# One program for the first pass and the layer steps, and the last sequence's output projection in another bank

**Trace summary.** The page is one execution under the profiler, slowest core; times in us unless marked ns, Lnnn a source line. Parts: engine busy times, 40 slices in busy tenths (PEclk is TensorE's granted clock), DMA queues, the critical chain, the costliest instruction groups (busy, mean ns, idle before and its releaser), DMA issues.

```text
span 1373.1 us, 41553 instructions
## 1 busy us (share of the span) xinstructions
PE 1283.3 (93%) x14362; PEld 1036.0 (75%) x14362; DVE 1264.9 (92%) x2438; ACT 928.1 (68%) x1859; POOL 1078.1 (79%) x1235
## 2 busy tenths in 40 slices
PE   4758999999999999999999999999999999999974
PEld 2436788887888888888888788888888888887863
DVE  6759999999999999999999999999999999999962
ACT  4644676667777667766777667666777666667752
POOL 6747788888888888888888888888888888888851
PEclk9879999999999999999999999999999999999997
DMA  7741011011110011101110111111111111111100
GB/s 223 189 100 32 21 29 25 20 25 27 27 27 19 19 27 27 23 19 27 27 29 21 25 40 43 23 35 42 42 42 34 34 42 33 27 40 42 42 17 23
DMA packets 159703, 55.15 MB, mean 40 GB/s; under 512 B 121976, under 2 KB 156834, under 8 KB 159650
## 3 DMA queue, kind: packets, MB, share of 16 engines
q1 hardware_dynamic: 158738, 54.29, 16.7%
q10 hardware_dynamic: 912, 0.17, 0.1%
HBM read 12.49 MB, written 8.39 MB: 15 GB/s over the span
## 4 chain that ended last, share of the span: by engine, by line
PE 74%; DVE 10%; issue 6%; ACT 2%; POOL 1%; DVEq 1%; POOLq 0%; ACTq 0%
PE p_s L1327 7%; PE p_s L1317 6%; PE p_o L1338 5%; PE p_t L1344 4%; PE p_t L1279 4%; PE p_k L1338 4%; DVE rot L1066 4%; PE p_k L1288 3%; PE p_s L1309 3%; PE p_key L1257 2%; PE p_q L1344 2%; PE p_q L1257 2%; PE p_v L1257 2%; PE p_v L1258 2%; PE p_v L1259 2%
## 5 line engine op out<-in xcount | busy, mean ns | idle before, releaser
L815 POOL TENSOR_TENSOR qk_n<-rot 128x1024 f32<-128x1024 f32 x128 | 306.0, 2391 | 9.1 <-DVE rot L1066 8.6
L824 POOL TENSOR_TENSOR qk_n<-qk_n,rn 128x1024 f32<-128x1024 f32 x128 | 244.1, 1907 | 10.0
L832 POOL TENSOR_TENSOR oT_lo<-oT,oT_hi 128x512 fp32r<-128x512 f32 x128 | 164.2, 1284 | 10.6 <-ACT oT_hi L942 10.5
L1097 DVE TENSOR_REDUCE mx<-p_s 128x4 f32<-128x512 f32 x256 | 171.9, 682 | 0.5
L1104 DVE TENSOR_TENSOR below<-p_s,mx 128x512 f32<-128x512 f32 x256 | 169.4, 682 | 1.1
L927 ACT ACTIVATE probs<-p_s 128x512 f32<-128x512 f32 x256 | 146.0, 596 | 30.4 <-PE p_s L1327 24.0
L1066 DVE TENSOR_TENSOR rot<-p_q,turns 128x1024 f32<-128x1024 f32 x128 | 154.8, 1210 | 5.3 <-ACT sq L903 4.5
L1066 DVE TENSOR_TENSOR rot<-p_key,turns 128x1024 f32<-128x1024 f32 x128 | 155.5, 1215 | 1.4 <-POOL qk_n L815 1.3
L1076 DVE TENSOR_REDUCE ss<-sq 128x16 f32<-128x1024 f32 x128 | 155.1, 1212 | 1.0
L1327 PE MATMUL p_s<-ident,below 128*128 128x128 f32 x1024 | 148.4, 272 | 5.0 <-DVE below L1104 4.1
L903 ACT ACTIVATE sq<-p_key 128x512 f32<-128x512 f32 x128 | 77.0, 602 | 99.6 <-PE p_key L1259 53.2
(11 more groups left out here) (188 smaller groups left out, 3807.7 us busy)
## 6 DMA issues: line engine op xcount, KB each, us to landing
v_mix<-v_own SPq DMA_DIRECT2D x224, 128.0 KB, 2.7
u<-in_u SPq DMA_DIRECT2D x16, 256.0 KB, 4.6
xT<-xnT SPq DMA_DIRECT2D x16, 256.0 KB, 4.2
first_sums<-u SPq DMA_DIRECT2D x16, 256.0 KB, 3.7
acc<-first_sums SPq DMA_DIRECT2D x16, 256.0 KB, 3.1
out<-acc SPq DMA_DIRECT2D x16, 256.0 KB, 2.7
wqkv_raw<-in_wqkv SPq DMA_DIRECT2D x2, 768.0 KB, 9.1
w_raw<-in_w SPq DMA_DIRECT2D x2, 341.0 KB, 5.7
```

The source lines that it names most:

```text
L815: nc.gpsimd.tensor_tensor(qk_n[:, r % 2].rearrange("p a (h d) -> p a h d", h=2), rot[:, 0].rearrange("p a (h d) -> p a h d", h=2), rot_swa ...
L824: nc.gpsimd.tensor_tensor(qk_n[:, r % 2], qk_n[:, r % 2], rn[:, r % 2].unsqueeze(2).to_broadcast([P, 2 * HEADS, DH]), ALU.mult).then_inc(q ...
L832: nc.gpsimd.tensor_tensor(oT_lo[:, :, at], oT[:, r % 2], oT_hi[:, :, at].bitcast(F32), ALU.subtract).then_inc(o_lo_ready, 1)
L1097: nc.vector.tensor_reduce(mx[:, g, :], p_s[g][:, :, :], AX.X, ALU.max).then_inc(max_done[g], 1)
```

**Starting point.**

| | us |
|---|---|
| median of 3 runs | 1383.43 |
| lowest, highest | 1377.06, 1383.65 |
| the profiled execution's own time | 1375.13 |
| its span | 1373.1 |

**Reference program.**

```python
def reference(u, dt, A, Bmat, C, D, norm_w, wqkv, q_scale, k_scale, wo, ln_g, ln_b, w1, b1, w2, b2):
    xn = layernorm(u)                       # u: (16, 512, 128) float32
    # a state space pass: rmsnorm, projection to 64 states, a decaying scan over time, projection back
    y = ssm(rmsnorm(xn, norm_w), dt, A, Bmat, C) + D
    x = xn
    for l in range(2):                      # two transformer layers
        h = shift_token(x)
        q, k, v = split(h @ wqkv[l], 3)     # 8 heads of 64, l2norm, scales, rotary with xpos
        o = local_attention(q, k, v)        # windows of 64: own and previous one
        x = x + o @ wo[l]
        h = layernorm(shift_token(x)) * ln_g[l] + ln_b[l]
        a, g = split(h @ w1[l] + b1[l], 2)  # 341 hidden values
        x = x + (a * gelu(g)) @ w2[l] + b2[l]
    return u + y + x
```

**Patch.** The block is made once and shared, so that each engine goes from its part of the first pass into its part of the steps. In place of the meeting, each engine waits at the start of the steps for a list of semaphores (`early_over`), and before step 1 for the rest (`late_over`). Buffers that the first pass still uses at its end are laid behind a spacer, apart from those that the steps write first; the semaphores are kept through both parts. The last pair's sums move to VectorE's part of the steps (`last_sums`), and the constants of the hidden layer move one round ahead. The order inside both projections changes. Piece 31's output projection goes to the bank `p_key`, at the end of step 32 in place of the start of step 33, with its addition. In steps 32 and 33 TensorE gets `idle` matmuls whose result nobody reads, and a table load is left out in step 33.

```diff
@@ build
+        block = ctx.enter_context(nc.Block())
...
-            first_pass(nc, first, i, u_tok, acc_tok, w)
+            done = first_pass(nc, first, block, ctx, i, u_tok, acc_tok, w)
...
-            layer_steps(nc, layers, acc_tok, out_tok, w)
+            layer_steps(nc, layers, block, ctx, done, acc_tok, out_tok, w)
@@ first_pass
+EARLY_PAIRS = 5
+APART = 896
...
+    sb("apart", [P, APART])
+
+    u = sb("u", [P, NB * SEQ])
...
     p_x = [pb(f"p_x{h}", [P, SEQ]) for h in range(2)]
+    p_fold = pb("p_fold", [P, LAYERS, 2, HB])
     p_proj = [pb(f"p_proj{h}", [2 * S, SEQ]) for h in range(2)]
     p_rms = pb("p_rms", [2 * S, SEQ])
     p_y = [pb(f"p_y{h}", [P, SEQ]) for h in range(2)]
-    p_fold = pb("p_fold", [P, LAYERS, 2, HB])
...
+    def early_over(eng):
+
+        for count, signals in ((2, (wqkv_split, w1_split, w2_split)), (1, (wo_split, folded)), (4, (rests_pool,)), (6, (rests_dve, turns_ready)),
+                               (2, (b1_ready,)), (16 * 2 * EARLY_PAIRS, (acc_out[0],)), (2 * PAIR_STEPS, (xn_turned, projected)),
+                               (PAIR_STEPS, (rms_spread, drive_ready, rms_copied))):
+            for signal in signals:
+                eng.wait_ge(signal, count)
+
+    def late_over(eng):
+
+        eng.wait_ge(acc_out[1], 16 * 2 * (PAIR_STEPS - EARLY_PAIRS))
         for h in range(2):
-            sp.wait_ge(xT_in[h], 2 * 16 * PAIR_STEPS // 2)
-        sp.wait_ge(acc_out, 16 * NB)
+            eng.wait_ge(xT_in[h], 2 * 16 * PAIR_STEPS // 2)
+
+    def last_sums():
+        for g in range(2):
+            at = bass.ds((2 * (PAIR_STEPS - 1) + g) * SEQ, SEQ)
+            nc.vector.wait_ge(y_done, 2 * PAIR_STEPS)
+            nc.vector.tensor_tensor(u[:, at], p_y[g][:, :], u[:, at], ALU.add).then_inc(acc_ready, 1)
+
+    def sums_over(eng):
+        eng.wait_ge(acc_ready, NB)
...
-            add_sums(n - 2)
+            if n - 2 < PAIR_STEPS - 1:
+                add_sums(n - 2)
...
             if n == PAIR_STEPS - 1:
                 constants_of_attention()
-        constants_of_hidden()
+                constants_of_hidden()
@@ layer_steps
+    def out_bank(b):
+
+        return p_key if isinstance(b, int) and b == STEPS - 1 else p_v
...
         for s in range(3):
+            if s == 1:
+                late_over(eng)
             step(s, 0)
...
+        early_over(pool)
         run(pool, step)
...
-            if there(s - 2):
+            if there(s - 1) and there(s - 2):
                 act.preload_act_table_set(EXP_TABLES)
...
-        act.wait_ge(zeroed, 6)
+        early_over(act)
         run(act, step)
...
+            if out_bank(b) is p_key:
+                after_step(dve, ffn_done, b - 1)
+            nc.vector.tensor_tensor(h2[0:WIN, 0:SEQ], out_bank(b)[0:WIN, :], xT[0:WIN, columns(b, layer)], ALU.add)
...
-            add_to_x(s - 2, layer)
+            if out_bank(s - 2) is p_v:
+                add_to_x(s - 2, layer)
...
+            if out_bank(s - 1) is p_key:
+                add_to_x(s - 1, layer)
             add_result(s - 2, layer)
...
+        early_over(dve)
         nc.vector.memset(kT[:, :, 0:WIN], 0.0).then_inc(zeroed, 1)
...
+        last_sums()
         dve.wait_ge(zeroed, 6)
         run(dve, step)
...
-            if 0 in pairs:
-                after_tile(pe, o_lo_ready, b, TILES - 1)
-            for c in pairs:
-                nc.tensor.matmul(p_v[:, :], w["wo_lo"][:, layer, c, :], oT_hi[:, c, :], start=(c == 0), stop=False)
-                nc.tensor.matmul(p_v[:, :], w["wo_hi"][:, layer, c, :], oT_lo[:, c, :], start=False, stop=False)
-                last = nc.tensor.matmul(p_v[:, :], w["wo_hi"][:, layer, c, :], oT_hi[:, c, :], start=False, stop=(c == PAIRS - 1))
...
+            after_tile(pe, o_hi_ready, b, TILES - 1)
+            for c in range(PAIRS):
+                nc.tensor.matmul(dst[:, :], w["wo_lo"][:, layer, c, :], oT_hi[:, c, :], start=(c == 0), stop=False)
+                nc.tensor.matmul(dst[:, :], w["wo_hi"][:, layer, c, :], oT_hi[:, c, :], start=False, stop=False)
+            after_tile(pe, o_lo_ready, b, TILES - 1)
+            for c in range(PAIRS):
+                last = nc.tensor.matmul(dst[:, :], w["wo_hi"][:, layer, c, :], oT_lo[:, c, :], start=False, stop=(c == PAIRS - 1))
+            last.then_inc(wo_done, 1)
...
+                after_step(pe, gated_hi_ready[j], b)
+                nc.tensor.matmul(p_v[:, :], w["w2_lo"][r, layer, j, :], gated_hi[j][r], start=(j == 0), stop=False)
+                nc.tensor.matmul(p_v[:, :], w["w2_hi"][r, layer, j, :], gated_hi[j][r], start=False, stop=False)
+            for j in range(HB):
+                r = slice(0, HROWS[j])
                 after_step(pe, gated_lo_ready[j], b)
-                nc.tensor.matmul(p_v[:, :], w["w2_hi"][r, layer, j, :], gated_lo[j][r], start=(j == 0), stop=False)
-                nc.tensor.matmul(p_v[:, :], w["w2_lo"][r, layer, j, :], gated_hi[j][r], start=False, stop=False)
-                last = nc.tensor.matmul(p_v[:, :], w["w2_hi"][r, layer, j, :], gated_hi[j][r], start=False, stop=(j == HB - 1))
+                last = nc.tensor.matmul(p_v[:, :], w["w2_hi"][r, layer, j, :], gated_lo[j][r], start=False, stop=(j == HB - 1))
             last.then_inc(w2_done, 1)
+
+        def idle(s, of, count):
+
+            if not (isinstance(s, int) and s in of):
+                return
+            after_tile(pe, p_ready[0], STEPS - 1, TILES - 1)
+            for _ in range(count):
+                nc.tensor.matmul(p_s[0][:, :, :].rearrange("p j c -> p (j c)"), w["wqkv_hi"][:, 1, 0:P], w["wqkv_hi"][:, 1, 0:512],
+                                 start=True, stop=True)
...
-            project_out(s - 2, layer, (0,))
-            project_out(s - 2, layer, (1, 2, 3))
+            if out_bank(s - 2) is p_v:
+                project_out(s - 2, layer)
...
             turn_h2(s - 2)
+            idle(s, (STEPS + 1,), 16)
...
             turn_hn(s - 2)
+            idle(s, (STEPS + 1,), 5)
...
             hidden(s - 2, layer, 2, 0)
+            idle(s, (STEPS + 1,), 4)
...
+            if isinstance(s, int) and s == 0:
+                sums_over(pe)
             scores(s, 0)
...
+            if out_bank(s - 1) is p_key:
+                project_out(s - 1, layer)
+            idle(s, (STEPS, STEPS + 1), 5)
             turn_x2(s - 2, layer)
 
+        early_over(pe)
         run(pe, step)
```

More of the change, by code:

```diff
@@ L117, in build, with first_pass @@
         }
+        block = ctx.enter_context(nc.Block())
         with ExitStack() as first:
-            first_pass(nc, first, i, u_tok, acc_tok, w)
+            done = first_pass(nc, first, block, ctx, i, u_tok, acc_tok, w)
         with ExitStack() as layers:
-            layer_steps(nc, layers, acc_tok, out_tok, w)
+            layer_steps(nc, layers, block, ctx, done, acc_tok, out_tok, w)
 PAIR_STEPS = NB // 2
-def first_pass(nc, ctx, i, u_tok, acc_tok, w):
+EARLY_PAIRS = 5
+APART = 896
+def first_pass(nc, ctx, block, signals, i, u_tok, acc_tok, w):
     def sb(name, shape, dt=F32):
@@ L136, in sem @@
     def sem(name):
-        return ctx.enter_context(nc.semaphore(name))
+        return signals.enter_context(nc.semaphore(name))
     wqkv_raw = sb("wqkv_raw", [P, LAYERS, 3 * INNER])
@@ L155, in first_pass @@
     c_raw = sb("c_raw", [2 * S, D])
-    c_mat = sb("c_mat", [2 * S, D])
     dt_a = sb("dt_a", [2 * S, 2])
     col = sb("col", [2 * S, 24])
-    decay = sb("decay", [2 * S, SEQ])
-    u = sb("u", [P, NB * SEQ])
+    xn = sb("xn", [P, 2, TILES, D])
     stats = sb("stats", [P, 2, TILES, 6])
@@ L169, in first_pass @@
     rms = sb("rms", [P, 2, 2, TILES])
-    xn = sb("xn", [P, 2, TILES, D])
+    sb("apart", [P, APART])
+    u = sb("u", [P, NB * SEQ])
+    c_mat = sb("c_mat", [2 * S, D])
+    decay = sb("decay", [2 * S, SEQ])
     xnT = sb("xnT", [P, 2, 2, SEQ])
@@ L190, in first_pass @@
     projected, drive_ready, rms_spread, rms_copied, scanned = sem("projected"), sem("drive_ready"), sem("rms_spread"), sem("rms_copied"), sem("scanned")
-    y_done, acc_ready, acc_out = sem("y_done"), sem("acc_ready"), sem("acc_out")
+    y_done, acc_ready = sem("y_done"), sem("acc_ready")
+    acc_out = [sem(f"acc_out{h}") for h in range(2)]
+    turns_ready, rests_pool, rests_dve, b1_ready = sem("turns_ready"), sem("rests_pool"), sem("rests_dve"), sem("b1_ready")
     vec = lambda a: a.rearrange("(a b) -> a b", b=1)
@@ L227, in first_pass @@
     thirds = [(slice(0, HM), slice(0, HB - 1)), (slice(0, HROWS[-1]), slice(HB - 1, HB))]
-    block = ctx.enter_context(nc.Block())
     @block.sync
@@ L250, in store_sums @@
                 sp.wait_ge(acc_ready, b + 1)
-                sp.dma_start(acc_tok[b], u[:, b * SEQ:(b + 1) * SEQ].rearrange("p (t d) -> p t d", t=TILES)).then_inc(acc_out, 16)
+                sp.dma_start(acc_tok[b], u[:, b * SEQ:(b + 1) * SEQ].rearrange("p (t d) -> p t d", t=TILES)).then_inc(acc_out[m // EARLY_PAIRS], 16)
         for b in range(4):
@@ L314, in scale_tables @@
```

(52 more changed lines are left out.)

**Effect.**

| | before, us | after, us |
|---|---|---|
| median of 4 runs each | 1380.24 | 1361.93 |
| lowest, highest | 1376.18, 1383.65 | 1358.68, 1363.93 |
| the profiled execution's own time | 1375.13 | 1358.68 |
| its span | 1373.1 | 1356.8 |

What follows compares the result with a forecast made beforehand. TensorE was taken to bound the body, busy 197.44 of 200 us. Gains of 7, 4.5, some 1.5 and 0.4, given as 13.5 us together, took 1383.4 to 1370; likeliest 1368 us, range 1358 to 1375.

Steps and rivals of the forecast that it cites:

- the 2 us taken off for the one run that lay lower: Whole time: one of three runs of the kernel before lay 6 us lower, so 1368 us likeliest, not 1370.
- The body gives nothing: Body of the program: products are only reordered and TensorE hardly waited for the low parts, so no gain expected.
- The strongest way to the other side: All 32 steps: split order delays sums by 0.65 us each, 1391 us; slower by over 0.5% had chance 0.04.
- The seam: First pass to steps: h split beside the output products, first projection near 83.2 in place of 90.40, 7 us gained.
- the 0.7 us set down for walking through the waits: Start of the steps: some 0.7 us for passing the waits before the first projection, near 83.2.
- The last projection: Last sequence's output projection: own bank, high products while GpSimd finishes, sum near 1339.6 in place of 1344.18, 4.5 us gained.
- The clock: End: idle matmuls keep the clock up, last turn and first hidden products at about half the time, some 1.5 us.
- The table load: End of the kernel: a dropped table load gives 0.4 us.

**Why the prediction came close, and where its terms were off.**

The main cause of the gain is at the two ends, and the seam between the first pass and the layer steps is the largest piece: before, the first matmul of the steps waited until the last sums of the first pass were stored, which it does not need. With the seam alone put back (two programs and the meeting between them) the kernel took 1370.57 us where the kernel before took 1376.62, and its first projection started 11.08 us behind the last drive of the first pass, as before, in place of 3.15. Of the 16.3 us between the two spans, 7.93 lie there, 4.83 around the last sequence's output projection and 3.33 behind it. The time of 1361.93 us lies within the range given (1358 to 1375), 6 us under the forecast of 1368. A good part of that distance is the level it was counted from: 1383.4 was the median of three runs, nine later runs of the same kernel have 1376.62, and 1376.62 less the 13.5 of the forecast is 1363.1. This level and the terms that were set too small, below, both put the forecast too high; the 2 us taken off for the one run that lay lower made up a part of it.

- *The body gives nothing.* It held. From the first projection to the last turn of the attention's output both kernels take the same, 1243.27 and 1243.67 us, and five variants of the changed kernel between 1242.61 and 1245.02, the one with the old order of products being the longest. The strongest way to the other side, 21 us lost because the new order delays sums in every step, did not occur.
- *The seam: 7 us, with the first projection near 83.2, or 3.9 us behind the last drive.* Measured 7.93, or 3.15 us behind it. The mechanism was right; the 0.7 us set down for walking through the waits, for which no row was given, was not spent, as TensorE starts the projection at 81.86, just as its output products end (80.71 and 1.16). With one program whose steps wait for all stores of the first pass, 6.46 of the 7.93 us were lost again: the wait for the last sums and their landing was the cost. The meeting of the engines and the zeroing of buffers behind it make up the other 1.47.
- *The last projection: 4.5 us, by a bank of its own and its high products run early.* The size held (4.83, from the last turn of the attention's output to the sum behind the projection), but it is not the bank's alone. Against the changed kernel, with only the bank put back the stretch grew by 2.12 us; with only the old order of products put back it grew by 3.45, because TensorE then waited 1.77 us for the low part, and most of the products that followed started at half clock. The two amounts overlap. The kernel before had both, and most of its twelve products started 0.43 us apart, at half clock. The prediction has the clock only behind this projection; by the run with the old bank, about 1.6 of the 4.83 us can be had here by the clock, and 1.1 by an earlier start in the old bank.
- *The clock: 1.5 us, from the turn and the first hidden products.* This term was mis-sized. Without the idle matmuls the stretch from that sum to the end took 27.93 us in place of 25.59, so they gave 2.34. They do it as the prediction said: with TensorE waiting 5.70 us for the layer norm the granted clock of the two stretches at the end was 0.71 and 0.78, with idle matmuls 1.00. The Trainium skill says of the cause, in "TensorE: Matmul & The Clock Gate", section "What's actually happening": "the default state is throttled, and activity releases the throttle". The idle matmuls do not make the clock sure: in the run that waited for all stores the first hidden products still started at half clock, and the stretch took 26.68.
- *The table load: 0.4 us.* It held in the two traces: from the last gated value to the rounding that follows it 1.22 us before (1363.17 to 1364.39, as the load ended at 1364.38), 0.78 after (1347.83 to 1348.61). No run puts the load alone back.
- *Left out of the sum:* the order of products also shortens the last hidden layer. When the last low part is ready, one product is left in place of three; with the old order the last sum into x came 3.83 us after the last gated value, with the new one 3.35. That is 0.48 us.

Together the terms were set at 13.5 us (7, 4.5, 1.5 and 0.4 as written are 13.4) where the spans differ by 16.3: 0.93 more at the seam, 0.33 at the last projection, 0.84 by the clock, 0.48 left out; the first pass (0.61 shorter) and the body (0.40 longer) differ by less than traces of such kernels differ anyway. The medians differ by 18.3 us. The 2 us between that and the spans are less than the spread of the kernel before (1376.18 to 1383.65), and no trace tells where they lie.

**What to carry to other kernels.**

At a seam between two programs, look for what the first operation of the second really needs; here the gate that was put in asks for the last drive, which was ready nearly 7 us before the stores had landed, and one gate by semaphores in place of a full stop gave 7.93 us. The Trainium skill says in "Perfetto Trace Analysis", section "Optimization Strategy", that a kernel in which the most contended engine changes over time may gain by interleaving these regimes. Here the DMA engines are busy for 0.71 of the first 80 us and 0.14 of the body, and this trace agrees: with the end of the first pass and the start of the steps side by side, the seam is 7.93 us shorter.

In a drain, where the pipeline has no other work, order products by when their operands come and keep TensorE busy: the same reordering was worth at most 1.35 us in the full body, which is within the 2.4 us by which the traces differ there, and 3.45 us at the last projection.

When a run's total moves by more than the effect sought, cut the span at landmarks: leaving out the idle matmuls changed the total of a single execution by 0.1 us and the stretch that they act on by 2.34.

**What was not expected.**

The first pass differs from run to run more than anything else in the kernel. In seven traces the last drive started between 76.53 and 85.82 us, although nearly the same operations in the same order lead to it, while the body of 1243 us stayed within 2.4 us. In each trace, slices of 10 us of this pass show granted clocks between 0.66 and 1.00, at different places in different runs (between 60 and 70 us it is 0.66 before, 0.67 where the steps wait for all stores, 1.00 after). Over the first 76 us the two longest passes, 85.82 and 83.45 us, have the lowest mean clock, 0.87 each; the other five have 0.91 to 0.96. Whether the clock makes the pass longer, or a pass that waits more, for instance for transfers, is granted a lower clock, was not tried.

With the old order of products, a wait of TensorE of only 1.77 us before the last projection was followed by products most of which started at half clock, 0.43 us apart. In the changed kernel a wait of 2.04 us before the turn of hn (the normalised hidden input), with idle matmuls ahead of it, left the granted clock at 1.00; with the gate for all stores the same wait of 2.03 us, behind the same idle matmuls, was followed by half clock. So a wait of about 2 us went both ways here, and idle matmuls ahead of it did not decide it alone.
